# Two message-passing graph layers: what each fourth row gather of the next chunk waits for

## The chip, the cores and the metric

One core of one Trainium2 chip runs the whole kernel as one program. The metric is device time in microseconds (us), taken as the median of three runs. TensorE is called PE here, VectorE DVE, ScalarE ACT, GpSimd POOL and SyncE SP, as in the profile.

## The reference, cut to what matters

There are 6,250 nodes of 128 features and 206,250 edges that are sorted by destination. Layer 0 is attention over edges with a softmax per destination node; layer 1 is a product of query, key and edge attributes. Both end in a sum over the edges of each node and a normalization. The change is in layer 0 only.

```
# layer 0
xl = (x @ W_lin.T).reshape(N, 4, 32)
alpha = (xl[dst] * att_src).sum(-1) + (xl[src] * att_dst).sum(-1) + (ef * att_edge).sum(-1)
e = exp(leaky_relu(alpha) - segment_max(...)[dst])
out = segment_sum(xl[src] * e / (segment_sum(e, dst)[dst] + 1e-16), dst) + bias + x
x = layernorm(x + elu(layernorm(out) * gamma + beta))
# layer 1
alpha = sum(q[dst] * w * k[src], -1) / 4 * cutoff
x = layernorm(x + segment_sum(alpha * v[src], dst))
```

## The kernel before

Layer 0 walks over the edges in 17 chunks, each of 96 tiles of 128 edges (76 tiles in the last chunk). Twelve groups of 8 tiles make a chunk. Two halves of a large buffer (`ring`, seen as `x_rows`) hold the gathered source rows of two chunks, so while chunk s is computed, POOL gathers the rows of chunk s + 1 into the other half, one indirect DMA of 128 rows for each tile t (L532).

Each engine has its own program, and semaphores set the order between them. For each chunk:

- `maxima` (DVE with PE and ACT): scores, running maxima and exponentials. It begins at L857, when all rows of the chunk have landed. POOL tells it so with `chunk_ready` (L537 and L538), which stands behind tile 4 of the following chunk in POOL's program.
- `messages`: for each of 12 groups, DVE makes a one-hot matrix (L927) and the messages (L930, `msg_made`), PE multiplies them (`sums_group`, L633, `rows_summed`), ACT copies the sums out of PSUM (`copy_sums`, L735, `sum_rows_copied`), PE turns them (`turn_sums`, L640 and L641, `summed`) and DVE adds them to the node table (`add`, L942). DVE handles the groups two by two, here called a pair: message of group 2g, its part of the next chunk's scores (L830), the add of group 2g - 1, message of group 2g + 1, its scores part, the add of group 2g. So a message can be made only after the add, and with it the copy, two groups earlier. SP loads what the scores parts need (L482, L487, L490), and works out window starts in registers between them (L71, L74).
- `scores_so_far` (DVE, L847 behind PE L595), then `finish`: the nodes that are complete are normalized. PE turns the sums (L648 and L650, `fin_turned`), DVE normalizes twice (L952 to L974, `affine_made`; L978 to L985, `second_made`), ACT scales (L758), PE turns the result (L656, `x1_turned`) and multiplies it by three weight matrices (L663 to L670, `kv_made`), and ACT copies the parts out (L766 to L776, `q_part_copied`).

POOL doesn't gather freely. Ahead of every fourth tile `follow(t, s)` may wait for a step of the chunk that is being computed, always by `wait_here`, a wait with a semaphore increment behind it. `follow` is called with the number s of the chunk whose rows are gathered, so the step waited for belongs to chunk s - 1.

Layer 1 gathers from another table with its own pacing (L1211).

Of the kernel before, what the change touches and what calls it, by code (L numbers as in the profile page):

```python
# [29 lines left out]
CHUNK_GROUPS = 12  # L30
# [57 lines left out]
def wait_here(eng, sem, value, gate):  # L88


    eng.wait_ge(sem, value)
    eng.sem_inc(gate, 1)
# [238 lines left out]
def layer0(nc, S, sb, shared):  # L331
# [42 lines left out]
    x_fin_used = S("x_fin_used")  # L374
    affine_made = S("affine_made")
    exp_made = S("exp_made")
    second_made = S("second_made")
# [5 lines left out]
    q_part_copied = S("q_part_copied")  # L383
    fin_out = S("fin_out")
    fin_written = S("fin_written")
# [44 lines left out]
    msg_made = S("msg_made")  # L430
    rows_summed = S("rows_summed")
    sum_rows_copied = S("sum_rows_copied")
    summed = S("summed")
# [19 lines left out]
    with nc.Block() as block:  # L453
# [48 lines left out]
        @block.gpsimd  # L502
        def _(pool):
            ALL = 16 * CHUNK_TILES

            def follow(t, s):

                if t == 0:
                    wait_here(pool, q_part_copied, s * 2 - 1, pool_gate)
                elif t < 16:  # L510
                    wait_here(pool, dve_to_pe, STEPS * s - STEPS + (2 if t == 8 else 4), pool_gate)
                elif t == 16:
                    wait_here(pool, shifted, s, pool_gate)
                elif t == 20:
                    wait_here(pool, msg_made, s * CHUNK_GROUPS - CHUNK_GROUPS + 1, pool_gate)
                elif t < 72:
                    wait_here(pool, sum_rows_copied, s * CHUNK_GROUPS - CHUNK_GROUPS + (t - 20) // 4, pool_gate)
                elif t == 72:
                    wait_here(pool, fin_turned, s, pool_gate)
                elif t == 88:  # L520
                    wait_here(pool, x1_turned, s, pool_gate)
                elif t == 92:
                    wait_here(pool, kv_made, s * 2, pool_gate)

            def chunk(h, nth, s, tiles, before, following, first=False):

                wait_here(pool, idx_in[h], 16 * (nth + 1), pool_gate)
                wait_here(pool, rows_released, s + 1, pool_gate)
                for t in range(tiles):
                    if (t == 0 or t >= 8) and t % 4 == 0 and not first:  # L530
                        follow(t, s)
                    pool.indirect_dma_start(x_rows[:, h * CHUNK_TILES + t, :], None, k["x_table"],  # L532
                                            bass.IndirectOffsetOnAxis(idx[h][:, t:t + 1], 0))\
                        .then_inc(gathered[h], 16)
                    if t == 4:
                        if before is not None:
                            pool.wait_ge(gathered[1 - h], before)  # L537
                            pool.sem_inc(chunk_ready, 1)  # L538
                        if following is not None:

                            pool.dma_start(idx[1 - h], k["src_idx0"][bass.DynSlice(following, 1), :, :]
                                           .rearrange("o p n -> (o p) n")).then_inc(idx_in[1 - h], 16)
                        else:

                            pool.dma_start(idx[1 - h], k["src_tile"][:, 0:CHUNK_TILES]).then_inc(idx_in[1 - h], 16)

            chunk(0, 0, 0, CHUNK_TILES, None, 1, True)
            PAIRS = CHUNKS // 2 - 1

            with pool.Fori(0, PAIRS) as i:  # L550
                chunk(1, i, 2 * i + 1, CHUNK_TILES, ALL * (i + 1), 2 * i + 2)
                chunk(0, i + 1, 2 * i + 2, CHUNK_TILES, ALL * (i + 1), 2 * i + 3)
            chunk(1, PAIRS, CHUNKS - 2, CHUNK_TILES, ALL * (PAIRS + 1), CHUNKS - 1)
            chunk(0, PAIRS + 1, CHUNKS - 1, LAST_TILES, ALL * (PAIRS + 1), None)
            pool.wait_ge(gathered[0], ALL * (PAIRS + 1) + 16 * LAST_TILES)
            pool.sem_inc(chunk_ready, 1)
            pool.wait_ge(idx_in[1], 16 * (PAIRS + 2))

        @block.tensor
        def _(pe):  # L560
# [82 lines left out]
            def finish(s):  # L643
                with pe.Fori(0, passes) as r:
                    v = pe.snap(fin_visit)
                    wait_here(pe, sums_copied, v + 1, pe_gate)
                    for b in range(FIN):
                        pe.transpose(y_ps[:, b * P:(b + 1) * P], sT[:, b * P:(b + 1) * P], k["ident_sb"])  # L648
                    for b in range(FIN):
                        last = pe.matmul(dn_ps[:, b * HEADS0:(b + 1) * HEADS0], dT[:, b * P:(b + 1) * P],  # L650
                                         k["fold_sb"], start=True, stop=True)
                    last.then_inc(fin_turned, 1)

                    wait_here(pe, x1_made, v + 1, pe_gate)
                    for b in range(FIN):
                        last = pe.transpose(y_ps[:, b * P:(b + 1) * P], x1s[:, b * P:(b + 1) * P], k["ident_sb"])  # L656
                    last.then_inc(x1_turned, 1)

                    wait_here(pe, x1T_copied, v + 1, pe_gate)
                    def query(parts):  # L660
                        for b in range(FIN):
                            to = q_ps[parts % 2][:, b * P:(b + 1) * P]
                            last = pe.matmul(to, x1T[:, b * P:(b + 1) * P], k["w_sb"][:, 0:FEAT], start=True, stop=parts == 0)  # L663
                            for part in range(parts):
                                last = pe.matmul(to, k["neg_ident_bf"], q_rows[:, b, part, :], start=False, stop=part == parts - 1)
                        last.then_inc(q_made, 1)

                    query(0)
                    for b in range(FIN):
                        last = pe.matmul(kv_ps[b // 2][:, b % 2 * 2 * FEAT:(b % 2 + 1) * 2 * FEAT], x1T[:, b * P:(b + 1) * P],  # L670
                                         k["w_sb"][:, FEAT:], start=True, stop=True)
                        if b % 2 == 1:
                            last.then_inc(kv_made, 1)
                    for part in range(1, PARTS):
                        wait_here(pe, q_part_copied, 2 * v + part + 1, pe_gate)
                        query(part)
                    pe.reg_add(fin_visit, fin_visit, 1)

# [116 lines left out]
        def _(dve):  # L795
# [9 lines left out]
            dve.memset(carry, NEG)  # L805
            dve.memset(cols, 0.0)
            for credit, n in ((rows_released, 2), (ea_used, 2), (dst_used, 2), (scores_added, 2), (runs_used, 1),
                              (summed, 2), (x_fin_used, 1), (fin_written, 1), (q_part_copied, 1)):
                dve.sem_inc(credit, n)

            def first_pass():
# [707 lines left out]
```

## Time and profile before

| | us |
|---|---|
| median of 3 runs | 4959.02 (4958.12 to 4959.85) |
| the profiled execution, its own time | 4959.02 |
| span of its records | 4957.3 |
| POOL busy | 3076.0 (62%) |
| DVE busy | 2651.6 (53%) |
| PE busy | 2132.6 (43%) |
| ACT busy | 264.3 (5%) |

The profile has each engine's instructions with their start and duration, and for each stretch in which an engine stood idle what ended it: an instruction of another engine, a DMA, or "remote", an event that the profile ascribes to no instruction that it knows. "issue" is idle time in which the engine waited for nothing that the profile shows. The duration of a gather on POOL is that of making its descriptors; its rows land later. The ends of matmuls are modelled.

### The profile page before, as it was taken

Reading aid. Unit: us, or ns where it says so; the run is one execution under the profiler, and the core shown is the slowest. Engines: PE = TensorE matmul, PEld = TensorE weight load, DVE = VectorE, ACT = ScalarE, POOL = GpSimd, SP = SyncE. Lnnn points to the kernel's source line nnn. Section 1 sums busy time; section 2 is a strip of 40 time slices with the busy share of each in tenths; the row PEclk is TensorE's granted clock in tenths of the full one; section 3 lists DMA queues with packets and bytes.
Section 4 is the critical chain, followed back from the end, with each engine's and each line's share of the span. In section 5 each row is a group of like instructions: output and inputs, shape, how many; then the busy total and the mean of one; then the engine's idle time right before and its main releaser. Section 6 shows DMA issues by size and latency. Waiting matters only on the chain. (4 is left out here: it accounts for less than half of the span.)

```text
span 4957.3 us, 48938 instructions
## 1 busy us (share of the span) xinstructions
PE 2132.6 (43%) x10968; PEld 1744.4 (35%) x10968; DVE 2651.6 (53%) x5053; ACT 264.3 (5%) x645; POOL 3076.0 (62%) x3266
## 2 busy tenths in 40 slices
PE   2344545444444544444444443443443344433443
PEld 1233334333333433333333333333333333333333
DVE  2344454444445444444546666666666666666665
ACT  1000000000000000000010000000000000000000
POOL 5666666666666666666516666666666666666665
PEclk6566667666666666666665555555555555555555
DMA  6334443433444343344326655665566666665664
GB/s 148 103 101 112 111 108 106 111 100 100 111 113 108 106 109 103 100 109 114 93 90 190 193 183 187 189 184 180 184 185 191 185 190 186 189 186 181 188 187 130
DMA packets 373356, 711.83 MB, mean 144 GB/s; under 512 B 129400, under 2 KB 216744, under 8 KB 373048
## 3 DMA queue, kind: packets, MB, share of 16 engines
q0 software_dynamic: 130384, 326.81, 25.0%
q1 hardware_dynamic: 197896, 354.70, 22.3%
q10 hardware_dynamic: 45024, 29.80, 1.9%
q14 instruction: 41, 0.34, 0.0%
q8 instruction: 11, 0.18, 0.0%
HBM read 682.88 MB, written 28.15 MB: 143 GB/s over the span
## 5 line engine op out<-in xcount | busy, mean ns | idle before, releaser
L532 POOL DMA_INDIRECT ring<-x_table,idx x1612 | 1524.6, 946 | 916.4 <-issue 461.1
L1211 POOL DMA_INDIRECT ring<-kv_table,den_cols x1520 | 1436.7, 945 | 780.0 <-issue 448.5
L1253 PE MATMUL psum<-work,ring 128*128 128x42 f32 x3232 | 736.8, 419 | 429.5 <-DVE ring L1379 209.7
L1253 PEld LDWEIGHTS psum<-work,ring 128*128 128x128 f32 x3232 | 705.9, 330 | 483.2 <-issue 325.1
L1245 PE MATMUL psum<-ring,work 126*128 126x128 bf16 x1616 | 206.7, 308 | 986.5 <-DVE ring L1368 607.0
L633 PE MATMUL psum<-work 128*42 128x132 f32 x3232 | 598.6, 361 | 43.9 <-DVE work L930 30.0
L633 PEld LDWEIGHTS psum<-work 128*42 128x42 f32 x3232 | 489.4, 160 | 120.0 <-DVE work L930 40.4
L1245 PEld LDWEIGHTS psum<-ring,work 126*128 126x128 bf16 x1616 | 155.9, 139 | 1018.4 <-issue 783.3
L1365 DVE TENSOR_TENSOR psum<-psum,ring 128x1024 f32<-128x1024 f32 x202 | 248.2, 1229 | 450.2 <-issue 263.6
L942 DVE TENSOR_TENSOR sumT<-sumT,psum 128x42 f32 x202 | 40.2, 199 | 606.7 <-PE psum L641 565.2
L830 DVE TENSOR_TENSOR work<-dst_all,psum 126x1024 bf16<-126x1024 int32 x204 | 249.2, 1222 | 165.9 <-DMA dst_all<-dst_row_dram 94.1
L1355 DVE TENSOR_TENSOR work<-dst_all,psum 126x1024 bf16<-126x1024 int32 x202 | 246.7, 1221 | 86.7 <-issue 80.8
L640 PE MATMUL psum<-ident_sb,work 42*128 42x42 f32 x202 | 56.5, 279 | 509.1 <-ACT work L735 508.5
L1368 DVE TENSOR_TENSOR ring<-psum,ring 128x1024 f32<-128x1024 f32 x202 | 247.4, 1225 | 24.1 <-issue 16.7
L1370 DVE TENSOR_REDUCE psum<-ring 128x64 f32<-128x1024 f32 x202 | 248.0, 1228 | 18.5
L1379 DVE TENSOR_TENSOR ring<-ring,psum 128x1024 f32<-128x1024 f32 x202 | 246.8, 1222 | 18.3 <-issue 4.5
L930 DVE TENSOR_TENSOR work<-ring,psum 128x1056 f32 (+1 forms) x202 | 251.4, 1245 | 1.9 <-issue 1.8
L640 PEld LDWEIGHTS psum<-ident_sb,work 42*128 42x128 f32 x202 | 32.6, 161 | 622.1 <-issue 622.1
L584 PE MATMUL psum<-work,ai_win 126*48 126x512 bf16 x408 | 158.1, 478 | 85.8 <-DMA ai_win<-ai_table 56.3
L1211 POOL DMA_INDIRECT ring<-kv_table,idx x96 | 90.7, 945 | 158.8 <-issue 139.9
L656 PE MATMUL psum<-ident_sb,work 128*128 128x128 f32 x68 | 18.5, 427 | 368.9 <-ACT work L758 213.8
L857 DVE TENSOR_TENSOR score<-score,ring 128x384 f32<-128x384 f32 x17 | 13.9, 816 | 268.7 <-issue 141.5
(201 smaller groups left out, 2170.5 us busy)
## 6 DMA issues: line engine op xcount, KB each, us to landing
dst_all<-dst_row_dram SPq DMA_DIRECT2D x406, 512.0 KB
ring<-ea_dram SPq DMA_DIRECT2D x202, 512.0 KB
ring<-x_table,idx POOLq DMA_INDIRECT x1612
ring<-kv_table,den_cols POOLq DMA_INDIRECT x1520
ea_pair<-ea_turned_dram SPq DMA_DIRECT2D x102, 128.0 KB
kv_table<-work ACTq DMA_DIRECT2D x17, 512.0 KB
q_table<-work ACTq DMA_DIRECT2D x17, 384.0 KB
ring<-q_table SPq DMA_DIRECT2D x202, 31.5 KB
```

Source lines behind the costliest of these rows:

```text
L532: pool.indirect_dma_start(x_rows[:, h * CHUNK_TILES + t, :], None, k["x_table"], bass.IndirectOffsetOnAxis(idx[h][:, t:t + 1], 0))\
L633: last = pe.matmul(rows_ps[u], onehot[u][:, t, :], message[u][:, t, :], start=t == 0, stop=t == GROUP - 1)
L830: dve.tensor_tensor(out=onehotT[u], in0=dst_all[u][0:KWIN, :], in1=node_at[u].to_broadcast([KWIN, GP]), op=ALU.is_equal).then_inc(onehotT_ ...
L930: dve.tensor_tensor(out=message[u].rearrange("p t (f h) -> p t f h", h=HEADS0), in0=x_rows[:, bass.DynSlice((s % 2) * CHUNK_TILES + tile, ...
L1211: pool.indirect_dma_start(kv[j][:, t, :], None, k["kv_table"], bass.IndirectOffsetOnAxis(index[:, tile:tile + 1], 0))\
L1245: last = pe.matmul(q_ps[j % 2][:, t * P:(t + 1) * P], onehotT[j % 2][:, t * P:(t + 1) * P], q_win[j], start=True, stop=True)
L1253: last = pe.matmul(sum_ps[j % 2], message[j % 2][:, t, :], onehot[j][:, t, :], start=t == 0, stop=t == GROUP - 1)
L1355: dve.tensor_tensor(out=onehotT[j % 2], in0=dst_all[j % 2][0:KWIN, :], in1=node_at[j % 2].to_broadcast([KWIN, GP]), op=ALU.is_equal).then_ ...
L1365: dve.tensor_tensor(out=q, in0=q, in1=kv[j][:, :, 0:FEAT], op=ALU.mult)
L1368: dve.tensor_tensor(out=prod, in0=q, in1=w[j], op=ALU.mult).then_inc(q_used, 1)
L1370: dve.tensor_reduce(out=alpha, in_=prod.rearrange("p t (h d) -> p (t h) d", h=HEADS1), axis=AX.X, op=ALU.add)
L1379: dve.tensor_tensor(out=message[j % 2].rearrange("p t (h d) -> p t h d", h=HEADS1), in0=kv[j][:, :, FEAT:].rearrange("p t (h d) -> p t h d ...
```

## The change

The waits in `follow` are placed anew, and one semaphore's credit goes.

- Tile 0 waits for nothing (before: for the last `q_part_copied` of the finish before).
- Tiles 8 and 12 (DVE's steps in `maxima`) and 16 (`shifted`) are as before.
- Tiles 20, 24 and 28 wait for the first message. Before, 20 did so, and 24 and 28 waited for the first and second copy of sums.
- Tiles 32 to 72 wait for messages 2 to 12. Before, tiles 32 to 68 waited for copies 3 to 12, and 72 for `fin_turned`.
- Tile 76 waits for `fin_turned`, 80 for `affine_made`, 84 for `second_made`. Before, these three had no wait.
- Tiles 88 and 92 (`x1_turned`, `kv_made`) are as before.
- `q_part_copied` starts from 0 instead of 1, and PE's wait for it counts one less, which comes to the same.

```diff
             def follow(t, s):
-                if t == 0:
-                    wait_here(pool, q_part_copied, s * 2 - 1, pool_gate)
-                elif t < 16:
+                if t < 16:
                     wait_here(pool, dve_to_pe, STEPS * s - STEPS + (2 if t == 8 else 4), pool_gate)
                 elif t == 16:
                     wait_here(pool, shifted, s, pool_gate)
-                elif t == 20:
+                elif t < 32:
                     wait_here(pool, msg_made, s * CHUNK_GROUPS - CHUNK_GROUPS + 1, pool_gate)
-                elif t < 72:
-                    wait_here(pool, sum_rows_copied, s * CHUNK_GROUPS - CHUNK_GROUPS + (t - 20) // 4, pool_gate)
-                elif t == 72:
+                elif t < 76:
+                    wait_here(pool, msg_made, s * CHUNK_GROUPS - CHUNK_GROUPS + (t - 28) // 4 + 1, pool_gate)
+                elif t == 76:
                     wait_here(pool, fin_turned, s, pool_gate)
+                elif t == 80:
+                    wait_here(pool, affine_made, s, pool_gate)
+                elif t == 84:
+                    wait_here(pool, second_made, s, pool_gate)
                 elif t == 88:
                     wait_here(pool, x1_turned, s, pool_gate)
-                elif t == 92:
+                else:
                     wait_here(pool, kv_made, s * 2, pool_gate)
...
-                    if (t == 0 or t >= 8) and t % 4 == 0 and not first:
+                    if t >= 8 and t % 4 == 0 and not first:
                         follow(t, s)
...
                     for part in range(1, PARTS):
-                        wait_here(pe, q_part_copied, 2 * v + part + 1, pe_gate)
+                        wait_here(pe, q_part_copied, 2 * v + part, pe_gate)
                         query(part)
...
-                              (summed, 2), (x_fin_used, 1), (fin_written, 1), (q_part_copied, 1)):
+                              (summed, 2), (x_fin_used, 1), (fin_written, 1)):
                 dve.sem_inc(credit, n)
```

## Rows read from the trace of the kernel before

**Rows 1.** The windows: layer 0 with gathers, its last chunk without, layer 1
```profile
core 0: us, PE busy (x) PEld busy (x) DVE busy (x) ACT busy (x) POOL busy (x), PEclk, DMA share, GB/s
190.00:2480.00 2290.00, 1088.39 (x5581) 808.17 (x5581) 1069.20 (x2624) 198.88 (x473) 1435.24 (x1523) 0.66 0.40 107
2480.00:2575.00 95.00, 46.42 (x304) 38.68 (x304) 41.93 (x125) 15.51 (x35) 0.00 (x0) 0.75 0.08 25
2575.00:4957.00 2382.00, 959.38 (x4916) 873.06 (x4916) 1500.98 (x2214) 36.26 (x85) 1527.37 (x1616) 0.50 0.60 185
```

**Rows 2.** The waits of layer 0: us in total, times, longest us
```profile
ACT work L735 <- remote: 892.4, 96, 17.5
...
POOL ring L532 <- ACT work L735: 309.0, 109, 5.5
...
DVE score L857 <- issue: 141.5, 10, 18.9
...
DVE score L857 <- POOLq L538: 127.2, 7, 19.1
...
DVE score L847 <- remote: 23.9, 8, 6.5
```

**Rows 3.** The timeline of one chunk's first pair: start, us, engine, instruction, [idle before]
```profile
1214.76 3.74 PE L633 MATMUL psum<-work 128*42 128x132 f32 x16 [2.30 <-DVE work L930]
...
1217.09 1.25 DVE L930 TENSOR_TENSOR work<-ring,psum 128x1056 f32<-128x1056 f32 x1
...
1224.01 0.94 POOL L532 DMA_INDIRECT ring<-x_table,idx  x1 [0.30 <-issue]
...
1228.71 0.27 ACT L735 ACTIVATE work<-psum 42x132 f32<-42x132 f32 x1 [16.71 <-remote]
...
1229.82 0.94 POOL L532 DMA_INDIRECT ring<-x_table,idx  x1 [4.86 <-ACT work L735]
```

**Rows 4.** The timeline of the next pair of that chunk
```profile
1230.68 1.24 DVE L930 TENSOR_TENSOR work<-ring,psum 128x1056 f32 x1
...
1234.29 2.06 PE L633 MATMUL psum<-work 128*42 128x132 f32 x16
...
1238.55 0.94 POOL L532 DMA_INDIRECT ring<-x_table,idx  x1 [0.30 <-issue]
...
1241.22 0.27 ACT L735 ACTIVATE work<-psum 42x132 f32<-42x132 f32 x1 [7.74 <-remote]
...
1242.39 0.94 POOL L532 DMA_INDIRECT ring<-x_table,idx  x1 [2.90 <-ACT work L735]
```

**Rows 5.** The timeline of the last chunk, in which POOL gathers nothing
```profile
2511.55 2.00 PE L633 MATMUL psum<-work 128*42 128x132 f32 x16
...
2513.58 0.27 ACT L735 ACTIVATE work<-psum 42x132 f32<-42x132 f32 x1 [2.38 <-PE psum L633]
```

**Rows 6.** SP's timeline ahead of the first chunk, while POOL gathers without a pause
```profile
58.29 0.37 SPq L490 DMA_DIRECT2D ai_win<-ai_table  x1
62.36 0.70 SPq L482 DMA_DIRECT2D ea_pair<-ea_turned_dram  x1
...
120.48 0.70 SPq L482 DMA_DIRECT2D ea_pair<-ea_turned_dram  x1
...
149.88 0.70 SPq L482 DMA_DIRECT2D ea_pair<-ea_turned_dram  x1
```

**Rows 7.** The timeline from the end of two finishes to the next maxima
```profile
1034.85 0.16 DVE L985 SCALAR_TENSOR_TENSOR shift<-mv,rstd 128x4 f32<-128x4 f32 x1 [0.54 <-issue]
...
1048.38 0.94 POOL L532 DMA_INDIRECT ring<-x_table,idx  x1 [0.30 <-issue]
...
1177.95 0.16 DVE L985 SCALAR_TENSOR_TENSOR shift<-mv,rstd 128x4 f32<-128x4 f32 x1 [0.53 <-issue]
...
1193.13 0.95 POOL L532 DMA_INDIRECT ring<-x_table,idx  x1 [0.30 <-issue]
...
1196.53 0.82 DVE L857 TENSOR_TENSOR score<-score,ring 128x384 f32<-128x384 f32 x1 [18.42 <-POOLq L538]
```

## The prediction, made before the changed kernel was run

> **What bounds the kernel now.** I read the page first, then the windows by stage. Layer 1 takes 2382 us and isn't touched. The stretch of layer 0 in which the rows of a following chunk are gathered takes 2290 us for 16 chunks [rows 1], some 143 us each, and POOL is busy for 1435 us of it. No engine is near full there, so the order of the waits sets the time, and the table of waits is the second view.
>
> It names one wait above all: ACT, at the copy of the sums L735, stands idle 892 us, 96 times, until an event that the profile ascribes to no known instruction ("remote") [rows 2]. That is six times in each of 16 chunks, the first group of each pair. POOL in turn waits 309 us for these copies. The third wait is DVE's at L857, 141.5 + 127.2 = 269 us in 17 chunks [rows 2]: the last gathers of a chunk are held back by the steps of `finish`.
>
> The timeline shows the first wait close up. In the first pair PE starts the sums of group 0 at 1214.76 and has them by 1218.50, but ACT copies them only at 1228.71 [rows 3], 10.2 us later. POOL had been gathering without a pause up to 1224.01 + 0.94 = 1224.95, and then stood still. In the next pair the sums of the first group are there at 1234.29 + 2.06 = 1236.35, the copy comes at 1241.22, 4.9 us later, and POOL's burst of 8 gathers had ended at 1239.49 [rows 4]. The delay after the end of the sums differs, but the next burst starts only 1.1 to 1.2 us after the copy, and from the burst's end to the copy it is 1.73 us here. I went through the pairs of four chunks: in every pair but the first it lies between 1.7 and 1.9 us, while the time from the end of the sums varies by more than 1 us. In the last chunk, where nothing is gathered, the sums end at 2513.55 and the copy starts at 2513.58 [rows 5]. So I take it that in a long burst of gathers PE's signals get through late, and that a pause of POOL lets them through.
>
> The start of the program shows the same in another engine. POOL gathers there without a pause. SP's DMA instruction takes 0.37 us at 58.29, 0.70 us at 62.36 and from then on, and one round of its loop takes 149.88 - 120.48 = 29.4 us [rows 6], where a pair in the messages takes 1241.22 - 1228.71 = 12.5 us [rows 3, 4] with one such round in it.
>
> **The change, part by part.** A gather takes (1238.55 - 1229.82) / 7 = 1.247 us [rows 3, 4].
>
> *Tiles 24 to 35.* This is the large term. Now POOL pauses ahead of tile 24, because copy 1 isn't there, and the pause is what lets the copy through. After the change, tiles 24 and 28 ask for message 1, which PE used at 1214.76, and tile 32 asks for message 2, ready at 1217.09 + 1.25 = 1218.34 [rows 3]. Both are long there when POOL comes to them. So 12 more gathers follow without a pause, 12 x 1.247 = 15.0 us, up to 1224.95 + 15.0 = 1239.9. Tile 36 asks for message 3, which needs copy 1. Only there does POOL stop, and with the 1.73 us of the pairs the copy comes at 1241.6 instead of 1228.7: 12.9 us late. What is queued behind it is all of the chunk: PE's turn, DVE's add, message 3. Bounds: nothing, if signals come through after some 10 us whether POOL pauses or not (the copy now is 10.2 us late), and 15.0 us, if the copy keeps its 3.8 us behind the burst [rows 3]. I take 12.9, by the pairs, which are the more numerous rows.
>
> *Tiles 36 to 75.* The trigger moves from a copy to the message made after it, 1230.68 + 1.24 = 1231.92, 3.2 us after the copy [rows 4]. So bursts start 3 us later, and the sums of the first group of a pair, which end 7.6 us after the copy (1236.35 less 1228.71), then lie 3.5 us into a burst instead of 6.5. They should get through, and the block falls upon a later group. Letting a block begin some 6.5 us into a burst and end 1.73 us after it, I count copies 1 to 4 in 20.5 us, 4 to 8 in 25.5 and 8 to 12 in 20.5 (there the messages run out of tiles), 66.5 together. Now the eleven steps take five pairs of 12.5 and one group, which is no more than 1234.29 - 1228.71 = 5.6 us [rows 3, 4], so at most 68. I take 0. Bounds: POOL starts later in each pair and is otherwise as blocked, 2.9 us x 5 = +14.5; the blocks vanish and POOL's 8 x 1.247 = 10.0 us set the pair instead of 12.5, 2.5 x 5.5 = -13.8.
>
> *Tiles 72 to 84.* More of the gathers are done before `finish`, and three new waits space the rest. DVE's wait at L847 of 23.9 us [rows 2], 1.5 us for each of 16 chunks, lies at the end of a burst and should go: -1.5. Behind the new wait for `second_made` 12 gathers are left, so tile 95 can start no earlier than a signal of 0.8 us (as from a copy's end to the burst, 1229.82 less 1228.98 [rows 3]) and 11 x 1.247 = 13.7 us after it, 14.5 us. Now it starts 1193.13 - 1178.11 = 15.0 us after, held by `kv_made`, and in another chunk 1048.38 - 1035.01 = 13.4 us [rows 7]. So the wait costs between 0 and 1.1 us, mostly nothing, as PE's and ACT's work behind L985 covers it. I take +0.3. If that cover went, each us there would be 16 us, since DVE can't start the next maxima before (18.4 us of idle time [rows 7]).
>
> *Tile 0 and the credit.* Tile 0 follows tile 95 in the trace with the usual pause of 0.30 us, as the copy it waits for is long made. PE's wait comes to the same number. Both nothing; the cover is the four gathers from tile 92.
>
> Sum for a chunk: 12.9 + 0 - 1.5 + 0.3 = 11.7 us, and 16 chunks make 187 us. The profiled execution took 4959.02 us by its own time, which is also the median, for a span of 4957.3. 4959 + 187 = **5146 us**.
>
> **The rivals.** (a) *The slowness feeds itself.* With the burst of the first pair at least 47 us long (from tile 95 of the chunk before, at 1193.13 [rows 7]), SP falls behind as at the start of the program [rows 6], and the pairs don't recover: the upper bound of the pairs comes on top, 11.7 + 14.5 = 26.2 us a chunk, 419 us, 5378 us. For it speaks the 29.4 us round; against it that message waits still stop POOL again and again.
>
> (b) *Bursts hold nothing back.* The link between burst end and copy would then run the other way round or be a third thing, as the next burst is itself started by a copy. Every copy comes when it comes now; the tail of the chunk is still set by `second_made`, `x1_turned` and `kv_made`: -1.5 + 0.3, or 4959 less 19, and with nothing at L847 to gain 4959 plus 5. Against it: the last chunk [rows 5] and the start [rows 6].
>
> The Trainium skill ("SBUF — State Buffer", section "SBUF: two separate sides") says that PE and ACT have ports of their own and never wait on anyone, and that only DVE and GpSimd share a pair. By it no burst of POOL could hold back a copy by ACT of PE's sums, and the time would be that of rival (b). The 892 us of ACT's wait and its absence in the last chunk [rows 2, 5] speak against its holding for signals, so (b) keeps a small chance.
>
> (c) *Later bursts free the pairs.* This is the one on the other side. If a block needs more than 6 us of burst and PE's work of a pair is over before, no pair is blocked any more, and POOL's 10.0 us set it: -13.8 us a chunk. If in addition copy 1 comes as now, 10 us after its sums, the chunk gains 13.8 + 1.2 = 15.0 us, 240 us, 4719 us. It decides for faster from the point where the pairs give back more than the first one loses, 11.7 us a chunk with the other terms, or 2.3 us on each of five pairs. For it speaks that the second group of a pair, early in the burst, is never delayed now; against it, that message waits are ahead of the copies, so that POOL pauses less, not more.
>
> **How the numbers follow.** Forecast 0.52, (a) 0.15, (b) 0.08, (c) 0.25. A difference under 0.2% can't be told from none here. (c) can come with any part of its gain, hence I let the range begin at half of it, 4840, and it ends with (a), 5380. About 0.1 is left out on each side. The forecast's own range is 5060 to 5230 (a first pair late by 7.5 to 18 us). Slower: forecast, (a) and a part of neither (b) nor (c), 0.68. Same: most of (b), 0.07. Faster: 0.25.
>
> **What would show it.** In the first pair of each chunk POOL's gathers run on for 12 tiles and copy 1 starts some 45 us after L857, not 32 [rows 3, 7] (1241.6 less 1196.53). ACT's "remote" wait at L735 is longer at its longest (about 30 us, not 17.5 [rows 2]). The wait at L847 is gone, and L985 to L857 is as long as now. The period of a chunk is some 155 us. I am wrong if copy 1 stays where it is: then the pause isn't what lets it through.

## The result, and the profile after

| | before | after |
|---|---|---|
| median, us | 4958.57 (4956.83 to 4959.85, 4 runs) | 5265.88 (5236.37 to 5280.17, 4 runs) |
| the profiled execution, us | 4959.02 | 5263.09 |
| span of its records, us | 4957.3 | 5261.4 |

The changed kernel is slower: the ratio is 1.0618, with a 95% interval of 1.0598 to 1.0638. That is 307 us, or 19.2 us for each of 16 chunks. In the changed kernel all line numbers behind `follow` are higher by 2 (L735 is L737, L857 is L859), and in the experiments they shift by as many lines as the edit adds or takes.

The windows of the kernel after, by stage (the same columns as in [rows 1]):

```profile
190.00:2799.00 2609.00, 1134.45 (x5632) 847.27 (x5632) 1077.43 (x2625) 206.16 (x480) 1439.51 (x1523) 0.63 0.34 94
...
2894.00:5261.00 2367.00, 956.65 (x4908) 871.40 (x4908) 1496.71 (x2207) 36.35 (x85) 1523.41 (x1608) 0.50 0.60 185
```

The stretch of layer 0 with gathers took 2290 us and takes 2609 [rows 1]. DVE has as many instructions there, give or take one, and DVE, ACT and POOL are busy for about as long (POOL 1439.5 us, before 1435.2). PE is busy for 46 us more, as its granted clock is 0.63 there and was 0.66, but a matmul of the sums takes 365 ns on average and took 361, so this is 0.06 us for the 16 of a group. Layer 1 is unchanged. So the loss is waiting, and the table of waits of layer 0 (us in total, times, longest us) says where:

```profile
ACT work L737 <- remote: 1095.7, 100, 20.9
...
ACT work L737 <- PE psum L635: 392.4, 93, 6.4
...
POOL ring L534 <- DVE work L932: 334.5, 71, 7.6
...
DVE score L859 <- issue: 268.0, 17, 18.5
...
DVE ahead L869 <- remote: 150.4, 16, 10.3
```

ACT's wait for an unknown event at the copy grew from 892 to 1096 us [rows 2], and its longest from 17.5 to 20.9 us, not to 30. DVE's wait ahead of the next maxima is as long as it was (268.0 against 141.5 + 127.2). POOL's wait is now for messages (L932). The last line is a new wait, in the midst of the maxima: DVE stands still there in 16 of 17 chunks, 9.4 us each time, where the old L867 waited for an unknown event once, 4.3 us. The wait of the old L847 (now L849) for an unknown event fell from 23.9 us in 8 cases to 7.1 us in one.

The timeline of the chunk whose maxima begin at 1164.06 shows the first pair (start, us, engine, instruction, [idle before]):

```profile
1164.06 0.82 DVE L859 TENSOR_TENSOR score<-score,ring 128x384 f32<-128x384 f32 x1 [17.33 <-issue]
...
1175.76 0.95 DVE L869 TENSOR_TENSOR_SCAN ahead<-edge_change,psum 128x384 f32<-128x384 f32 x1 [10.25 <-remote]
...
1177.54 0.95 POOL L534 DMA_INDIRECT ring<-x_table,idx  x1 [4.34 <-DVE ahead L869]
...
1190.52 1.25 DVE L932 TENSOR_TENSOR work<-ring,psum 128x1056 f32<-128x1056 f32 x1
...
1191.82 3.74 PE L635 MATMUL psum<-work 128*42 128x132 f32 x16 [2.29 <-DVE work L932]
...
1204.53 0.28 ACT L737 ACTIVATE work<-psum 42x132 f32<-42x132 f32 x1 [15.47 <-remote]
...
1212.84 0.95 POOL L534 DMA_INDIRECT ring<-x_table,idx  x1 [0.30 <-issue]
1217.33 0.28 ACT L737 ACTIVATE work<-psum 42x132 f32<-42x132 f32 x1 [12.53 <-remote]
...
1218.31 1.24 DVE L932 TENSOR_TENSOR work<-ring,psum 128x1056 f32 x1
...
1220.39 0.95 POOL L534 DMA_INDIRECT ring<-x_table,idx  x1 [6.60 <-DVE work L932]
```

Three things are to be seen against [rows 3, 7] and the row of message 1 before:

```profile
1213.46 1.24 DVE L930 TENSOR_TENSOR work<-ring,psum 128x1056 f32<-128x1056 f32 x1
```

Message 1 (L932) ends 27.7 us after the start of the maxima; before it ended at 1214.70, 18.2 us after. POOL, which used to gather right through the maxima, stands still up to 1177.54, as tile 8 asks for DVE's L869. That step itself starts only 2.6 us behind POOL's last gather of the burst, which ended at 1173.21. And it is the *second* copy that waits for the end of a burst: POOL's last gather starts at 1212.84, and copy 2 comes at 1217.33. Copy 1 comes at 1204.53, in the midst of the gathers.

From such timelines the following table is made: means over chunks 1 to 14, in us after L857 (or its like) of the chunk. "Message 1" is its end, the others are starts.

| | message 1 | copy 1 | copy 2 | copy 12 | L985 | next L857 |
|---|---|---|---|---|---|---|
| before | 18.4 | 32.5 | 36.9 | 99.6 | 126.7 | 144.7 |
| after | 27.2 | 39.4 | 52.7 | 121.4 | 146.1 | 164.1 |

The period grew by 19.4 us: 15.8 up to copy 2, 6.0 from copy 2 to copy 12 (68.7 against 62.7), -2.4 from there to L985, and nothing from L985 to the next maxima (18.0 both times).

### The profile page after: what moved, and what is told of

It reads as the page before. It is cut to its first block and busy times, and to the rows that moved or that the text cites. A ratio compares the mean times of both kernels' runs of the same rounds, so it can differ in the third digit from the quotient of the medians.

```text
span 5261.4 us, 48966 instructions
## 1 busy us (share of the span) xinstructions
PE 2168.6 (41%) x10968; PEld 1775.0 (34%) x10968; DVE 2661.5 (51%) x5053; ACT 267.6 (5%) x645; POOL 3086.0 (59%) x3266
## 5 line engine op out<-in xcount | busy, mean ns | idle before, releaser
L1372 DVE TENSOR_REDUCE psum<-ring 128x64 f32<-128x1024 f32 x202 | 248.1, 1228 | 18.5
L932 DVE TENSOR_TENSOR work<-ring,psum 128x1056 f32 (+1 forms) x202 | 251.4, 1245 | 0.0
L658 PE MATMUL psum<-ident_sb,work 128*128 128x128 f32 x68 | 18.5, 427 | 329.8 <-ACT work L760 329.8
L859 DVE TENSOR_TENSOR score<-score,ring 128x384 f32<-128x384 f32 x17 | 13.9, 817 | 268.0 <-issue 268.0
## 6 DMA issues: line engine op xcount, KB each, us to landing
ring<-q_table SPq DMA_DIRECT2D x202, 31.5 KB
```

What stands on the lines that cost most here:

```text
L932: dve.tensor_tensor(out=message[u].rearrange("p t (f h) -> p t f h", h=HEADS0), in0=x_rows[:, bass.DynSlice((s % 2) * CHUNK_TILES + tile, ...
L1372: dve.tensor_reduce(out=alpha, in_=prod.rearrange("p t (h d) -> p (t h) d", h=HEADS1), axis=AX.X, op=ALU.add)
```

## Experiments

"Theory" is the prediction's (a long burst of gathers holds signals back, and a pause lets them through), extended by what each result taught. Ratios are to the kernel before on the same chip. The chips differ a little: the kernel before took 4953 us beside the first set (the first four rows) and 4952 beside the third (tail free, sums as triggers, four tiles earlier), 5013 us beside the second (no pacing, eight tiles earlier, messages in place, copies ahead) and 5047 beside the last run. So of the periods below some 2 us (second set) and 4 us (last run) are the chip's, taken from the difference in total less what lies behind the last maxima. With no pacing the finish of a chunk runs beside the next burst, up to the next maxima.

| | ratio (95%) | message 1 | copy 1 | copy 2 | copy 12 | L985 | next L857 |
|---|---|---|---|---|---|---|---|
| finish waits alone | 1.0059 (1.0042 to 1.0076) | 26.8 | 35.3 | 39.7 | 102.4 | 128.2 | 146.6 |
| message waits alone | 1.0562 (1.0544 to 1.0579) | 22.3 | 42.9 | 52.6 | 119.4 | 144.7 | 161.1 |
| after, one pause more | 1.0623 (1.0606 to 1.0641) | 27.1 | 35.7 | 40.1 | 121.6 | 146.4 | 164.4 |
| plain loads | one run | 17.8 | 21.6 | 27.1 | 68.6 | 92.5 | 105.8 |
| no pacing | one run | 107.3 | 111.1 | 114.3 | 158.9 | 203.4 | 204.3 |
| eight tiles earlier | 1.0071 (1.0043 to 1.0099) | 18.5 | 22.3 | 30.8 | 94.1 | 122.9 | 149.8 |
| messages in place | 1.0249 (1.0211 to 1.0287) | 21.6 | 33.8 | 38.2 | 110.7 | 139.8 | 156.8 |
| copies 12 tiles ahead | 1.0416 (1.0386 to 1.0447) | 20.3 | 47.6 | 54.9 | 118.5 | 143.9 | 160.5 |
| tail free | 1.0047 (1.0030 to 1.0064) | 18.1 | 31.9 | 36.3 | 98.9 | 126.3 | 146.1 |
| sums as triggers | 1.0012 (1.0003 to 1.0022) | 19.7 | 32.8 | 37.4 | 98.5 | 127.1 | 144.6 |
| four tiles earlier | 1.0054 (1.0038 to 1.0071) | 18.3 | 27.2 | 31.6 | 96.9 | 123.0 | 146.5 |
| no pause up to the maxima | 1.0100 (1.0065 to 1.0134) | 34.5 | 43.3 | 47.7 | 111.3 | 146.1 | 152.6 |

**Is it the gathers?** Each four gathers are replaced by one plain DMA of as many rows. They are consecutive rows of the table: the rows that the edges name are left out.

```diff
-                    pool.indirect_dma_start(x_rows[:, h * CHUNK_TILES + t, :], None, k["x_table"],
-                                            bass.IndirectOffsetOnAxis(idx[h][:, t:t + 1], 0))\
-                        .then_inc(gathered[h], 16)
+                    if t % 4 == 0:
+                        pool.dma_start(x_rows[:, h * CHUNK_TILES + t:h * CHUNK_TILES + t + 4, :],
+                                       k["x_table"][t * 64:t * 64 + 512, :].rearrange("(b p) w -> p b w", p=P))\
+                            .then_inc(gathered[h], 16)
...
```

> The kernel before, but every four gathers of layer 0 are one plain DMA of POOL that fetches as many rows of the same size from consecutive places of the same table (so the rows aren't those that the edges name). Bytes and waits are as before, POOL's work of making descriptors one by one from indices is gone. If the slowing comes from POOL making descriptors for gathers, ACT's remote wait at L735 falls from 892 us to under 100 and a pair takes 9 us or less; the chunk is then bound by its own chain, under 125 us, about 4600 us. Rival (the traffic of the rows itself slows the signals): a pair still takes 12.5 us, 4900 to 4960 us.

It took 4264.29 us, against 4953 us of the kernel before on that chip, and less than the theory had it. Its waits, one line; its timeline, the sums of the first group and their copy; its window over 16 chunks:

```profile
ACT work L736 <- PE psum L634: 836.9, 202, 6.6
```
```profile
759.24 3.74 PE L634 MATMUL psum<-work 128*42 128x132 f32 x16 [2.29 <-DVE work L931]
...
763.02 0.27 ACT L736 ACTIVATE work<-psum 42x132 f32<-42x132 f32 x1 [6.54 <-PE psum L634]
```
```profile
106.00:1787.00 1681.00, 962.19 (x5584) 724.83 (x5584) 1062.14 (x2624) 200.44 (x471) 289.76 (x392) 0.72 0.47 145
```

All 202 copies now wait for PE's sums, and none for an unknown event. A copy follows the sums by 0.04 us, where it took 10.2 in [rows 3]. The DMA engines are busier than before (share 0.47, 145 GB/s, against 0.40 and 107 in [rows 1]). So it isn't the load on the DMA engines that delays the copies, but POOL's gathers. The edit changes two things at once, though: the kind of the DMA, and the number of DMA instructions, a fourth as many (POOL is busy for 290 us, before 1435). Which of them counts no run separates. Layer 0's period of 105.8 us is also less than the gathers themselves allow: 96 x 1.247 = 119.7 us of POOL's time. So as long as the rows are gathered, freeing the signals alone can save at most 25.0 us of the 144.7.

**Are the pauses worth anything?** POOL asks for no step of the others.

```diff
-                    if (t == 0 or t >= 8) and t % 4 == 0 and not first:
+                    if False:
                         follow(t, s)
```

> The kernel before, and POOL asks for no step of the other engines ahead of its gathers in layer 0 (only for free rows and for its indices). Theory (a long burst of gathers holds the other engines' signals and register work back, and pauses let them through): POOL gathers 96 tiles, about 120 us, in one burst, ACT's remote wait becomes the longest of all runs, the pairs need well over 12.5 us each, and the time lies above the changed kernel's 5266 us, at 5400 to 5700. Rival (the pauses cost and give nothing): 4720 to 4965 us.

It took 5924.46 us, above even the theory's range. The waits, and the timeline around the end of one burst (with two of DVE's steps in it), with windows over the same time:

```profile
POOL ring L532 <- DVEq L1024: 1083.3, 13, 84.5
DVE ahead L867 <- remote: 1055.6, 12, 93.3
```
```profile
806.49 0.16 DVE L1072 TENSOR_TENSOR newton<-newton 128x4 f32<-128x4 f32 x1 [1.25 <-issue]
807.88 0.16 DVE L1074 SCALAR_TENSOR_TENSOR rstd<-newton,rstd 128x4 f32<-128x4 f32 x1 [1.23 <-issue]
...
878.95 0.85 PE L603 MATMUL psum<-ident_sb,score 128*128 128x128 f32 x3
...
887.71 0.95 POOL L532 DMA_INDIRECT ring<-x_table,idx  x1 [0.31 <-issue]
...
903.26 0.95 DVE L867 TENSOR_TENSOR_SCAN ahead<-edge_change,psum 128x384 f32<-128x384 f32 x1 [89.22 <-remote]
```
```profile
870.00:888.00 18.00, 3.86 (x19) 3.24 (x19) 0.00 (x0) 0.60 (x1) 13.53 (x15) 0.50 0.32 83
...
890.00:895.00 5.00, 0.00 (x0) 0.00 (x0) 0.00 (x0) 0.00 (x0) 0.00 (x0) 0.50 0.00 0
895.00:900.00 5.00, 0.00 (x0) 0.00 (x0) 0.00 (x0) 0.00 (x0) 0.00 (x0) 0.50 0.00 0
900.00:903.00 3.00, 0.00 (x0) 0.00 (x0) 0.00 (x0) 0.00 (x0) 0.00 (x0) 0.50 0.00 0
```

One burst of all 96 gathers of a chunk runs through the finish into the maxima, and DVE stands still inside them for 89 us. For most of it PE, whose L603 it needs, is itself held in the finish; from the end of L603 at 879.80 DVE waits 23.5 us more. POOL's last gather ends at 888.66. From 890 to 903 no engine works and no byte is moved, and only at 903.26, 14.6 us after the burst, DVE goes on; behind the 14 bursts of 96 it is 14.1 to 14.7 us. So something of a burst outlasts its last gather, and in the trace no transfer is under way in that time.

Two parts of the expectation failed. The pairs aren't slow here: POOL waits up to 84.5 us for free rows (the first line of the waits), the pairs run meanwhile, 47.8 us from copy 1 to copy 12 as against 47.0 with plain loads and 67.1 before, and only 2 of 202 copies wait for an unknown event. The whole loss is in the finish and the maxima. And more than signals between engines is slow in the burst: L1072 and L1074 are steps of DVE alone, each behind a drain of the one before, and start 1.39 us apart. In the finish of [rows 7] they start 0.24 us apart:

```profile
1175.66 0.16 DVE L1072 TENSOR_TENSOR newton<-newton 128x4 f32<-128x4 f32 x1
1175.90 0.16 DVE L1074 SCALAR_TENSOR_TENSOR rstd<-newton,rstd 128x4 f32<-128x4 f32 x1
```

Code loading can't be the cause: the two DMA queues of instructions (q8 and q14) of the kernel before moved nothing from 380 to 2240 us, and its copies were late in every chunk.

**Which part of the change costs what?** Two kernels split it, and two more split the second of them. The first keeps the copies as triggers and adds the finish waits; the second has the message waits without those for `affine_made` and `second_made`; then the message waits are taken apart: the kind of trigger alone, and the distance alone.

```diff
# finish waits alone (against before)
+                elif t == 80:
+                    wait_here(pool, affine_made, s, pool_gate)
+                elif t == 84:
+                    wait_here(pool, second_made, s, pool_gate)
```

> The kernel before with two of the new waits alone: tile 80 for affine_made and tile 84 for second_made. Theory (an unbroken burst of POOL's gathers slows the signals of the other engines, and a pause lets them through): behind second_made 12 gathers of the chunk and then 24 of the next follow without a pause, so DVE's maxima of the next chunk run in an old burst. L857 to the first message should take 27 us instead of 18, as in the changed kernel, and the rest of the messages should stay, as the copies still pause POOL: about +9 us a chunk, 5100 us. Rival (the new waits in the finish are covered, as I predicted; all of the loss sits in the message waits): 4940 to 4965 us.

```diff
# message waits alone (against after)
-                elif t == 80:
-                    wait_here(pool, affine_made, s, pool_gate)
-                elif t == 84:
-                    wait_here(pool, second_made, s, pool_gate)
...
```

> The changed kernel without its waits at tiles 80 and 84, so the message waits, the fin_turned wait at 76 and the free tile 0 alone. Theory: L857 to the first message is 18 us again, the second copy still comes late, as the pauses at tile 24 are gone: about +10 us a chunk on the kernel before, 5120 us. Rival (the finish waits are covered, all is in the message waits): as the changed kernel, 5240 to 5280 us.

```diff
# messages in place (against before)
+                elif t < 64:
+                    wait_here(pool, msg_made, s * CHUNK_GROUPS - CHUNK_GROUPS + (t - 20) // 4 + 2, pool_gate)
                 elif t < 72:
                     wait_here(pool, sum_rows_copied, s * CHUNK_GROUPS - CHUNK_GROUPS + (t - 20) // 4, pool_gate)
```

> The kernel before; tiles 24 to 60 ask for messages 3 to 12 in place of copies 1 to 10, the very next message each time, so that only the kind of trigger changes and not how far ahead POOL is. Theory (the pairs lost 5.8 us a chunk in the changed kernel because bursts start 3 us later behind a message than behind a copy): about +5.8 us a chunk, 5045 us, and up to 5180 if the full 14.5 us a chunk come. Rival (they lost it because POOL runs 12 tiles further ahead, and the kind of trigger costs nothing): 4945 to 4975 us.

```diff
# copies 12 tiles ahead (against before)
-                elif t < 72:
-                    wait_here(pool, sum_rows_copied, s * CHUNK_GROUPS - CHUNK_GROUPS + (t - 20) // 4, pool_gate)
-                elif t == 72:
+                elif 36 <= t < 84:
+                    wait_here(pool, sum_rows_copied, s * CHUNK_GROUPS - CHUNK_GROUPS + (t - 32) // 4, pool_gate)
+                elif t == 84:
                     wait_here(pool, fin_turned, s, pool_gate)
```

> The kernel before with its copies asked for 12 tiles later: tile 36 asks for copy 1, tile 80 for copy 12, tile 84 for fin_turned, and tiles 24 to 35 for nothing new. So POOL runs 12 tiles further ahead, as in the changed kernel, but is released by copies. Theory (the distance alone makes the loss): copy 1 starts after POOL's burst up to tile 35, some 45 us or more after L857 instead of 32.7, and the time is 5150 to 5230 us. Rival (the message triggers are needed for the loss): under 5050 us.

Measured by ratio: finish waits 0.0059 x 4959 = 29 us, far from the 5100 us that I expected and yet above the rival's; message waits 279 us, nearer to the rival's figure; messages in place 123 us; copies ahead 206 us. The two halves of the message waits add up to 330, where both together take 279, and all three to 359, where the change takes 307: each part makes some of the stalls that another would have made. None of the expectations had that message 1 would come late without the finish waits too: at 23.6 to 31.0 us in 7 of 14 chunks with the message waits alone, in 5 with messages in place and in 4 with copies ahead.

*The distance* is a matter of the first pair. The timeline with copies 12 tiles ahead:

```profile
1143.65 0.81 DVE L857 TENSOR_TENSOR score<-score,ring 128x384 f32<-128x384 f32 x1 [16.52 <-issue]
...
1161.89 3.74 PE L633 MATMUL psum<-work 128*42 128x132 f32 x16 [2.29 <-issue]
...
1186.87 0.95 POOL L532 DMA_INDIRECT ring<-x_table,idx  x1 [0.30 <-issue]
1193.62 0.27 ACT L735 ACTIVATE work<-psum 42x132 f32<-42x132 f32 x1 [34.48 <-remote]
```

POOL gathers without a pause up to tile 35, and the copy of sums that were ready at 1165.63 comes at 1193.62, 50.0 us after L857. This is the prediction's first step in pure form. The burst's end moved by 15.7 us (44.2 us after L857, before 28.4), where 15.0 was forecast for the changed kernel, but from its end (1187.82) to the copy it is now 5.8 us, not 1.73 and not the 3.8 of [rows 3]. The other pairs take 63.6 us from copy 2 to copy 12, as good as before.

*The kind of trigger* is a matter of the later pairs. The timeline with messages in place:

```profile
1330.13 0.94 POOL L534 DMA_INDIRECT ring<-x_table,idx  x1 [5.20 <-DVE work L932]
...
1343.85 0.94 POOL L534 DMA_INDIRECT ring<-x_table,idx  x1 [0.30 <-issue]
1347.26 0.27 ACT L737 ACTIVATE work<-psum 42x132 f32<-42x132 f32 x1 [15.03 <-remote]
```

A message releases POOL 5.2 us after its pause began instead of 2.9. In that time copies and messages of the next group have passed as well, so three waits are met at once and 12 gathers run in one burst, 1330.13 to 1344.79; the copy comes 2.5 us behind it. In every chunk that I went through bursts of 12 stand between those of 4 and 8, and copy 2 to copy 12 takes 72.5 us instead of 62.7 (at most 2 of it this chip's). The changed kernel shows the same bursts of 12, and there it makes 6.0 us.

*The finish waits* make message 1 late, by 8.4 us, which no step of the prediction had. The timeline:

```profile
911.58 0.81 DVE L861 TENSOR_TENSOR score<-score,ring 128x384 f32<-128x384 f32 x1 [17.48 <-issue]
...
924.89 0.94 POOL L536 DMA_INDIRECT ring<-x_table,idx  x1 [4.67 <-DVE ahead L871]
...
937.87 1.24 DVE L934 TENSOR_TENSOR work<-ring,psum 128x1056 f32<-128x1056 f32 x1
...
947.69 0.27 ACT L739 ACTIVATE work<-psum 42x132 f32<-42x132 f32 x1 [11.28 <-remote]
```

POOL is released by `second_made` some 17.5 us ahead of the maxima and gathers the last 12 tiles and the next 8 without a pause; before, its last pause (for `kv_made`) ended some 7 us ahead. But the stop at tile 8 also cuts the burst of the first pair short, and copy 1 is only 2.8 us late.

**Does an old burst hold the maxima back?** First the waits of tiles 88 and 92 go ("tail free"), then also the one of tile 0.

```diff
-                elif t == 88:
-                    wait_here(pool, x1_turned, s, pool_gate)
-                elif t == 92:
-                    wait_here(pool, kv_made, s * 2, pool_gate)
...
-                    if (t == 0 or t >= 8) and t % 4 == 0 and not first:
+                    if t >= 8 and t % 4 == 0 and not first:
```

> The kernel before without the waits of tiles 88 and 92 (x1_turned, kv_made). Theory A (the end of the finish, not POOL, should set the next maxima, and these two pauses of 2 and 4 us only hold the last gathers back): L985 to L857 shrinks from 18.1 us to 14 or less, ratio 0.975 to 0.99. Theory B (message 1 is late whenever the maxima run in an old burst, as with the finish waits alone, where it came 9 us later): the one burst from fin_turned runs through the maxima, message 1 comes at 27 us or later instead of 18.2, and the ratio is 1.00 to 1.05.

> The kernel with the tail free (no waits at tiles 88 and 92) and, besides, none at tile 0: that kernel still paused POOL at tile 0, 6 us ahead of the next maxima, and message 1 was on time at 18.1 us. Now one burst runs from fin_turned, 37 us ahead of L857, into the maxima. Theory (the maxima are held back when they run late in an old burst; the changed kernel's burst began 17.5 us ahead of them): message 1 comes at 26 us or later in nearly every chunk, copy 1 at 35 to 40, ratio 1.01 to 1.03. Rival (the waits for affine_made and second_made made it late by themselves): message 1 stays at 18.2 us and the ratio is 0.985 to 1.003, as 6 us of pauses are gone.

With the tail free POOL made 24 gathers in one burst and then stopped at tile 0, until some 2 us ahead of the next maxima. Message 1 was on time, and the kernel 0.5% slower, so neither theory came: L985 to the next maxima took 19.8 us instead of 18.0, as the end of the finish came late behind the longer burst. Without tile 0's wait:

```profile
1056.87 0.94 POOL L528 DMA_INDIRECT ring<-x_table,idx  x1 [2.77 <-PE psum L646]
...
1088.35 0.83 DVE L853 TENSOR_TENSOR score<-score,ring 128x384 f32<-128x384 f32 x1 [4.32 <-issue]
...
1109.63 0.94 POOL L528 DMA_INDIRECT ring<-x_table,idx  x1 [12.14 <-DVE ahead L863]
...
1122.61 1.25 DVE L926 TENSOR_TENSOR work<-ring,psum 128x1056 f32<-128x1056 f32 x1
```

The burst is 31.5 us old when the maxima begin, and message 1 ends 35.5 us after their start. Together: a burst that began 7 us ahead gives 18.2 us, 16.5 to 17.7 us ahead 26 to 28, 31 to 35 us ahead 33 to 35.5, and a burst over the whole of a chunk 103 to 113 us. The age alone doesn't settle it in between: at 11.5 to 12.0 us message 1 came at 25 to 31 us, at 12.2 to 13.3 us at 18.2. The theory of the last run held for message 1 and the ratio (copy 1 came at 43.3 us, not at 35 to 40), its rival (the two waits by themselves) didn't.

**Would one pause mend it?** The changed kernel with a wait for copy 1 at tile 24.

```diff
+                elif t == 24:
+                    wait_here(pool, sum_rows_copied, s * CHUNK_GROUPS - CHUNK_GROUPS + 1, pool_gate)
```

> The changed kernel with one wait put back: tile 24 waits for the first copy of sums. Theory: POOL stops at tile 24 and the first copies come some 4 us after its burst, so the second copy comes at about 46 us after L857 instead of 53: 7 us a chunk less, about 5155 us. Rival (the delay of a copy has nothing to do with POOL's pauses): the copies stay where they are, POOL only falls further behind, 5266 us or more.

Copies 1 and 2 came 3.7 and 12.6 us sooner, yet copy 12 and the period stayed (121.6 and 164.4 us), and the 7 us a chunk that I expected didn't come. In the chunk that I followed, POOL ran 20 gathers unbroken after that pause (from 37.3 us after L857), because the messages for which tiles 28 to 40 ask are made by the time POOL comes to them, and the block fell upon copies 3 and 4. So a pause in one place only moves the debt; what counts is how many gathers stand between two pauses, everywhere.

**Is there a better place?** The waits four or eight tiles earlier, and the sums' end as trigger.

```diff
# four tiles earlier (against before)
-                elif t == 16:
-                    wait_here(pool, shifted, s, pool_gate)
-                elif t == 20:
+                elif t == 16:
                     wait_here(pool, msg_made, s * CHUNK_GROUPS - CHUNK_GROUPS + 1, pool_gate)
-                elif t < 72:
-                    wait_here(pool, sum_rows_copied, s * CHUNK_GROUPS - CHUNK_GROUPS + (t - 20) // 4, pool_gate)
-                elif t == 72:
+                elif t < 68:
+                    wait_here(pool, sum_rows_copied, s * CHUNK_GROUPS - CHUNK_GROUPS + (t - 16) // 4, pool_gate)
+                elif t == 68:
                     wait_here(pool, fin_turned, s, pool_gate)
```

> The kernel before with its waits eight tiles earlier: tile 12 asks for message 1, tiles 16 to 60 for copies 1 to 12, tile 64 for fin_turned, tile 76 for affine_made, and tile 8 for the second step of DVE. Theory (copy 1 is late because 23 gathers run unbroken across the maxima up to tile 23; a pause at tiles 12 and 16 lets it through): copy 1 starts some 25 us after L857, not 32.7, the later copies keep their distance to it, and with the time from copy 12 to L985 unchanged the 16 chunks give back about 6 us each: 4855 us, range 4830 to 4900. Rival 1 (POOL's own 120 us a chunk and its idle time of the pairs set the period): 4945 to 4965. Rival 2 (the longer burst behind fin_turned holds the finish back by as much or more): 4970 to 5050.

> The kernel before with the waits of tiles 20 to 72 four tiles earlier (tile 16 asks for message 1, tiles 20 to 64 for copies 1 to 12, tile 68 for fin_turned; the one for shifted goes). The burst across the maxima ends 5 us sooner. Theory (copy 1 follows that burst's end; the loss with eight tiles came only from the 28 gathers behind fin_turned, which held kv_made back): copy 1 at 27 to 28 us after L857, copy 12 4 to 5 us sooner, 20 gathers behind fin_turned, ratio 0.985 to 0.995. Rival (what is won at copy 1 is lost again behind fin_turned, as with eight tiles): 1.000 to 1.008.

```diff
# sums as triggers (against before)
-                    wait_here(pool, sum_rows_copied, s * CHUNK_GROUPS - CHUNK_GROUPS + (t - 20) // 4, pool_gate)
+                    wait_here(pool, rows_summed, s * CHUNK_GROUPS - CHUNK_GROUPS + (t - 20) // 4, pool_gate)
```

> The kernel before; tiles 24 to 68 ask for the end of PE's sums (rows_summed) in place of ACT's copies of them, some 0.5 to 1 us earlier each time. Theory (each us between a burst's end and the next start is on the path of a pair, as the message triggers showed in the other direction with 7.7 us a chunk): 6 pauses shorter by 0.5 us or more, ratio 0.985 to 0.992. Rival 1 (the pair's 12.5 us are set by the other engines' work): 0.998 to 1.002. Rival 2 (a burst that starts ahead of the copy holds the copy back): 1.01 or more.

Copy 1 obeyed: it came 32.5 us after L857 before, 27.2 with four tiles, 22.3 with eight. The time didn't: both kernels are slower, by 0.5% and 0.7%. Copy 12 is only 2.7 and 5.5 us sooner, and what is left goes behind `fin_turned`, where 24 and 28 gathers now follow without a pause and `kv_made` comes only after them. The wait of the next maxima with eight tiles, longest 29.8 us against 19.1 in [rows 2]:

```profile
DVE score L857 <- POOLq L538: 311.8, 11, 29.8
```

With the sums as triggers most chunks took 142.7 to 145 us (144.7 on average before), but in two of 14 POOL passed the tail without the pause for `kv_made`, and the next message 1 came late. In all it can't be told from the kernel before by the bound of 0.2%, which is rival 1. None of the kernels that do the whole computation was faster than the one before.

## Why the prediction was right in direction and short in size

Forecast were 11.7 us a chunk, 187 us in all and 5146 us. Measured were 19.4 and 307 us, 5266 us, above the forecast's own range (5060 to 5230) and inside the wide one. Step by step:

- **A long burst holds signals back, a pause lets them through.** Shown: without gathers no copy waits for an unknown event, without pauses the kernel takes 5924 us. Rival (b), that bursts hold nothing back, is refuted. The Trainium skill ("SBUF — State Buffer", section "SBUF: two separate sides") says that PE and ACT never wait on anyone at the ports of SBUF. The trace agrees for the copy itself: it takes 0.27 to 0.28 us, in a burst or not. What is late is its start, and the prediction's rival (b) had drawn on that sentence for the start too. The two rows of SP that the prediction compared, 0.37 and 0.70 us, are of two instructions (L490 and L482), but the reading stands: L482 took 0.38 us in each of the 88 cases behind 190 us with plain loads, and L490 took 0.69 us or more in the unbroken burst.
- **First pair, +12.9.** The term is under-sized, and its path was another. Measured: +15.8 up to copy 2. "with the 1.73 us of the pairs the copy comes at 1241.6" is where it failed: the lag behind a burst grows with the burst. It was 1.73 us behind 8 gathers, 2.2 on average behind 12, 3.8 behind the 28 of [rows 3], 5.8 behind 40 and 14.6 behind 96. The upper bound that I set by "keeps its 3.8 us behind the burst" was therefore no bound; with copies 12 tiles ahead the copy came 17.8 us later after L857 in the chunk shown than in [rows 3, 7]. In the changed kernel copy 1 came at 39.4, not 45, and it is copy 2 that pays. The stop at tile 8 breaks the burst there, which is likely why; with the message waits alone copy 1 came at 42.9.
- **Later pairs, 0 (bounds -13.8 and +14.5).** Mis-sized: +6.0. I noted that bursts start 3 us later behind a message, but took bursts of 8 as given. With the longer pause three waits are met at once, and bursts of 12 arise.
- **Finish, -1.5 and +0.3.** Measured -2.4 from copy 12 to L985, and 18.0 us from L985 to the next maxima, as before. POOL's first gather behind `second_made` started at 1147.56, 0.83 us after L987's end, as the working had it with 0.8. But "the cover" was looked at only up to the next L857. What the wait does is to lengthen the burst that the maxima run in: message 1 is 8.8 us late, which no term had. By itself this costs just 29 us of 4959: the burst behind it is shorter, and copy 1 is only 2.8 us late.
- **Tile 0, nothing.** Right here: with the finish waits alone tile 0 still asks, and the burst is of the same 20 gathers as in the changed kernel. It isn't so with the tail free, where that wait is the only pause ahead of the maxima: its removal takes message 1 from 18.1 to 34.5 us.
- **Rivals.** (a) didn't come: ACT's remote wait rose by 0.2 of itself only, and the pairs by 6.0 and not 14.5 us. (c) came in single pairs only: in one chunk of the changed kernel (maxima at 999.70) copy 7 starts 90.6 us after the maxima, copy 9 at 98.8, a pair of 8.3 us, but copy 11 only at 118.0, 19.2 us on. A pair that isn't blocked hands the block to the next.

So the forecast had the direction by its mechanism and missed the size: 7.7 us of 19.4 are missing, 6.0 of them in the later pairs and 2.9 in the first pair, less 1.2 in the finish. That the first pair came as near as it did is in part luck, since 8.8 of its 15.8 us are the late message 1, and the path worked out for copy 1 wasn't taken.

Open stays what it is that a burst leaves behind. It isn't bytes under way (0 GB/s for 13 us), and it isn't the load on the DMA engines. Open also is why copy 1 of the changed kernel, at 1204.53, gets through while POOL gathers. And the size of the single terms in the other chip's runs can't be told better than by about 2 us.

## What to carry to other kernels

Where POOL gathers rows with one indirect DMA after another beside other engines' work, look at the number of gathers between two pauses, all round the loop, and not at how early each wait could be met: a wait that costs POOL 2.8 us (309.0 us in 109 cases [rows 2]) may be what lets everyone else's signals through. A wait moved to an event that is "long there" is a pause removed, and it makes the burst across it longer, on both sides and into the next iteration. If the burst grows, take its after-effect from the longest bursts that the trace shows, and grow it with the length, rather than from the common short ones.

## What the runs showed of the hardware

- The lag from the end of a burst of gathers to the first signal that gets through grows with the burst. At the copies of sums it was 1.7 to 2.0 us on average for 8 gathers, 2.2 to 2.3 for 12, 3.4 to 4.6 for 28, 5.5 to 6.2 for 40 and 44, and at DVE's L867 14.1 to 14.7 for 96; from 28 on this is 0.13 to 0.15 us for each gather. The length alone doesn't fix it: behind 16 gathers it was 1.5 us with the finish waits alone, and behind 20, with one pause more, 2.71 us on average in the maxima and 3.75 at a copy. I had expected a constant.
- Inside a burst of 96 gathers steps of DVE that wait for no other engine started 1.39 us apart instead of 0.24.
- During that lag, 13 us of it in one case, all engines and the DMA engines were idle in the records.
- Plain DMAs of the same number of rows, a fourth as many instructions of the same engine, caused no such delay at 145 GB/s.
- With plain loads a chunk takes 105.8 us instead of 144.7; its 96 gathers alone need 119.7 us of POOL's time.
